# Half-row matmul pairs for the scores and the maxima of a two-layer gated cross-attention kernel

## The chip, the cores and the metric

One Trainium2 chip, one of its cores. The metric is the device time of one execution in microseconds; a kernel's time is the median of its runs. Five engines work side by side, each through its own queue: TensorE (PE, with its weight loads shown as PEld), VectorE (DVE), ScalarE (ACT), GpSimd (POOL) and SyncE (SP, which only issues transfers). They meet at semaphores.

## The reference, cut to what matters

Two layers, each a gated cross-attention and a gated feed-forward. `x` is 16 batches of 256 rows of 256; the context has 77 rows for each batch; there are 16 heads of 16.

```python
x = x + tanh(g_xattn[0]) * _L0_xattn_ref(_layernorm(x), ctx_1024, mask_Bx1xSxS2_if1, ...)
x = x + tanh(g_ffn[0]) * _L0_ffn_ref(_layernorm(x), ...)      # 8 experts, 2 for each row
x = x + tanh(g_xattn[1]) * _L1_xattn_ref(_layernorm(x), ctx_1024, ctx_1024, ..., mask_1x1xSxS2_ik0)
x = x + tanh(g_ffn[1]) * _L1_ffn_ref(_layernorm(x), ...)      # Fourier: one matrix and a bias
# in both cross-attentions, for each head:
scores = jnp.where(mask, -1e9, einsum('bhqd,bhkd->bhqk', q, k))
out = einsum('bhqk,bhkd->bhqd', softmax(scores / 4), v)       # then the output projection
```

## The kernel before, in words

The program has three stages: attention of layer 0 with the routing to experts (its steps begin at about 43 us), the experts (about 335 to 932), and attention of layer 1 with the Fourier product (after that, to the end). The change touches the first and the third only.

Each attention stage walks over the 16 batches in steps (`steps`). A step `b` of TensorE does three batches' work: it finishes the attention of `b`, prepares the queries of the next one (`nx`) and projects, normalises and multiplies the one before (`pv`). The order on each engine is written out by hand in that engine's function `step`; every engine works through its list in order and waits where a semaphore is not yet high enough. The first step has no `pv` (tail), the last no `nx` (front); 14 of 16 have both.

For the scores, the keys of a batch stand in a block-diagonal table `kbd`: 128 rows (eight heads of 16 channels, for each of two halves `c` of the heads) by 8 x 77 = 616 columns. A product of 128 of these columns with the queries `qT` (128 rows by 256) gives the scores of 128 keys for all 256 queries. `CHUNKS` says where the five chunks of 128 columns begin; ten chunks in all are taken in five groups of two. Each chunk takes three products (`PASSES`: high and low parts in 16 bits) and one more that adds the mask and subtracts the row's maximum (`masked`, L1525, from `mhead` and `mrhs`). Scores alternate between two banks of PSUM, `b_s`.

`expo` (ScalarE, L796 and L797) takes the exponential of a group twice, in 32 and 16 bits; `w_low` (VectorE, L471, in the text a "halving" of the weights, as it splits them into a high and a low half) makes the low part as the difference; `values` (TensorE, L1572) multiplies both with the values.

The maxima come first, from the high parts alone: `top_scores` (L1502 and L1504) multiplies queries and keys of four heads into one of two banks, 308 columns, and adds the mask with a second product; `maxima` (VectorE, L1081) reduces it into `bm`; eight such pairs for each batch. When all eight are reduced, `t_mask` (L1510) transposes mask and maxima, ScalarE copies them into `mrhs` (`m_out`, L786), and the scores of that batch can begin.

Around them lie: `t_att` (transposition of the attended rows, L1441), `proj_o` (L1583, L1585), `residual` on VectorE (L1106, then the row statistics L1004 to L1007), the root on GpSimd (L645, L646), `renorm` (L1113), `h2_norm` on ScalarE, `t_h2`, and then the router's logits in layer 0 or the Fourier product in layer 1. `place` (from L1145) ranks the rows of an expert in layer 0. `q_low` (L1065) makes the low part of the queries. `spread` (L1545) lays out the values.

Of the kernel before, what the change touches and what calls it, by code (L numbers as in the profile page):

```python
# [49 lines left out]
CHUNKS = (0, P, 2 * P, 3 * P, ROWS - P)  # L50
NCH = len(CHUNKS)
GS = KC * NCH // 2
NW = 8
# [17 lines left out]
def head_pieces():  # L71

    done, found = 0, []
    for j, start in enumerate(CHUNKS):
        for hh in range(HC):
            r0, r1 = max(start, done, hh * S2), min(start + P, (hh + 1) * S2)
            if r0 < r1:
                found.append((j, hh, r0 - start, r0 - hh * S2, r1 - r0))
        done = start + P
    return found  # L80
# [59 lines left out]
def build(nc, a, out):  # L140
# [27 lines left out]
    with ExitStack() as ctx:  # L168
# [6 lines left out]
        bank = [ctx.enter_context(nc.psum_tensor(f"bank{i}", [P, 512], F32)) for i in range(8)]  # L175
        b_t, b_proj, b_small = bank[0], bank[1], bank[2]
        b_s, b_top, b_pv = bank[3:5], bank[5], bank[6:8]
# [254 lines left out]
        def a_place(g):  # L432

            return b_top[:, 0:4 * S2] if g % 2 == 0 else b_small[:, 0:4 * S2]
# [12 lines left out]
        def bulk_at(layer, n):  # L447
# [3 lines left out]
            if name[0] == "k":  # L451
# [5 lines left out]
                    vall[:, b0:b0 + 2, 0], vall[:, b0:b0 + 2, 1])  # L457

# [288 lines left out]
        def _(act):  # L747
# [41 lines left out]
            def expo(b, g):  # L789
# [6 lines left out]
                act.activation(pr32[:, slot], b_s[slot][:], ACT.Exp, scale=ROOT)  # L796
                act.activation(pr[:, g, 0], b_s[slot][:], ACT.Exp, scale=ROOT).then_inc(s.weights, 1)  # L797
# [31 lines left out]
            def step(b, front, tail, pre, ld):  # L829
                nx, pv = b.after(1), b.after(-1)  # L830
                if tail:
                    a_hi(pv)
                expo(b, 0)
                expo(b, 1)
                if front:
                    h_hi(nx)
                expo(b, 2)
                expo(b, 3)
                if front:
                    q_hi(nx)  # L840
# [6 lines left out]
                expo(b, 4)  # L847
# [153 lines left out]
        def _(dve):  # L1001
# [75 lines left out]
            def maxima(b, g):  # L1077
# [4 lines left out]
                                  a_place(g).rearrange("p (h k) -> p h k", h=4),  # L1082
# [94 lines left out]
            def step(b, front, tail, pre, ld):  # L1177
# [14 lines left out]
                if pre:  # L1192
                    pre_stats(b.after(2))
                if front:
                    q_low(nx)
                    maxima(nx, 0)
                    maxima(nx, 1)
                    maxima(nx, 2)
                    maxima(nx, 3)
                w_low(b, 3)  # L1200
                if front:
                    maxima(nx, 4)
                if pre:
                    pre_norm(b.after(2))
                if front:
                    maxima(nx, 5)
                w_low(b, 4)
                if front:
# [227 lines left out]
        def _(pe):  # L1436
# [54 lines left out]
            def top_scores(b, g):  # L1491

                t, q = g // 4, g % 4
                dst = a_place(g)
# [11 lines left out]

            def t_mask(b):
# [6 lines left out]
            def scores(b, g):  # L1514

                def keys(j):
                    c, start = (2 * g + j) // NCH, CHUNKS[(2 * g + j) % NCH]
                    for n, (ki, qi) in enumerate(PASSES):
                        pe.matmul(b_s[(b.par + g) % 2][:, j * S:(j + 1) * S],  # L1519
                                  kbd[:, b.par, ki, c].rearrange("p h k -> p (h k)")[:, start:start + P],  # L1520
                                  qT[:, b.par, qi, c], start=n == 0, stop=False)

                def masked(j):
                    c, start = (2 * g + j) // NCH, CHUNKS[(2 * g + j) % NCH]
                    return pe.matmul(b_s[(b.par + g) % 2][:, j * S:(j + 1) * S],  # L1525
                                     mhead[:].rearrange("p h k -> p (h k)")[
                                         :, c * ROWS + start:c * ROWS + start + P],
                                     mrhs[:], start=False, stop=True)

                if g == 0:  # L1530
                    pe.wait_ge(s.queries_low, b.n + 1)
# [362 lines left out]
```

## Time and profile before

| | us |
|---|---|
| median of 3 runs | 1261.42 (1260.57 to 1262.33) |
| the profiled execution | 1261.12 |
| its span, from the first to the last instruction | 1259.6 |
| TensorE busy | 1161.3 (92%) |
| VectorE busy | 888.5 (71%) |
| ScalarE busy | 569.9 (45%) |
| GpSimd busy | 265.5 (21%) |

Busy times are sums over one execution. A TensorE product is pipelined: one lasts longer than the distance between the starts of two, so its share says that the engine had work, not that it was at its peak. In a timeline row the first number is the start in us from the start of the span, the second how long the instruction (or a merged row of equal ones, xN) took; what stands in brackets at the end is how long the engine was idle before it and who ended that.

### The profile page before, as it was taken

What the parts mean: (1) busy time and instruction counts of PE and PEld (TensorE: products, weight loads), DVE (VectorE), ACT (ScalarE), POOL (GpSimd) and SP (SyncE); (2) the same over time, 40 slices, a digit from 0 to 9 for tenths busy, and PEclk for the clock granted to TensorE, in tenths of its full rate; (3) what the DMA queues carried; (4) which work ended last, traced back from release to release, by engine and by line L of the source; (5) the groups of instructions that cost most, each with busy time, mean ns of one, the idle gap of its engine ahead of it and who ended that gap; (6) DMA issues with size and microseconds to landing.
All of it is one profiled execution on the core that took longest, in us unless ns stands there. A gap on an engine that the chain in (4) does not pass through costs nothing.

```text
span 1259.6 us, 35134 instructions
## 1 busy us (share of the span) xinstructions
PE 1161.3 (92%) x11815; PEld 969.2 (77%) x11816; DVE 888.5 (71%) x2695; ACT 569.9 (45%) x1187; POOL 265.5 (21%) x374
## 2 busy tenths in 40 slices
PE   5899999998699998999998999999998999999996
PEld 3688888886588887887886878888876778777784
DVE  4688888896475764856656667675566888878873
ACT  4566666675232422424224242422234656665653
POOL 6034444444210000000000000000003344444410
PEclk9999999998799999999998999999999999999998
DMA  9544444446350221212311212100013232222310
GB/s 278 212 138 151 147 149 149 147 139 211 114 163 31 68 93 40 84 62 64 96 39 60 92 60 91 43 30 30 26 52 90 67 93 79 85 82 84 92 31 26
DMA packets 82735, 119.34 MB, mean 95 GB/s; under 512 B 27325, under 2 KB 52557, under 8 KB 80588
## 3 DMA queue, kind: packets, MB, share of 16 engines
q1 hardware_dynamic: 64172, 60.32, 15.7%
q0 software_dynamic: 12848, 49.05, 12.0%
q10 hardware_dynamic: 5616, 8.78, 1.9%
q8 instruction: 46, 0.75, 0.3%
q14 instruction: 53, 0.43, 0.1%
HBM read 63.81 MB, written 47.58 MB: 88 GB/s over the span
## 4 chain that ended last, share of the span: by engine, by line
PE 76%; DVE 9%; issue 6%; ACT 3%; SPq 2%; ACTq 2%; DMA 1%; POOL 0%; DVEq 0%; POOLq 0%
PE bank L1758 27%; PE bank L1771 14%; PE bank L1585 7%; PE bank L1519 5%; PE bank L1441 5%; PE bank L1461 3%; PE bank L1572 3%; PE bank L1502 3%; PE bank L1504 2%; PE bank L1525 2%; PE bank L1596 1%; PE bank L1583 1%; PE bank L1487 1%; PE bank L1545 1%; DVE bm L1081 1%
## 5 line engine op out<-in xcount | busy, mean ns | idle before, releaser
L1758 PE MATMUL bank<-tiles,we 128*128 128x256 f16 (+1 forms) x3744 | 396.6, 260 | 11.8 <-issue 10.9
L1758 PEld LDWEIGHTS bank<-tiles,we 128*128 128x128 f16 x3744 | 326.5, 99 | 55.5 <-issue 21.7
L935 ACT ACTIVATE tiles<-bank 128x256 f32<-128x256 f32 (+1 forms) x312 | 109.5, 354 | 344.1 <-PE bank L1758 324.6
L1771 PE MATMUL bank<-we,tiles 128*128 128x256 f16 x1608 | 226.0, 275 | 19.7 <-DVE tiles L1372 18.8
L1368 DVE SCALAR_TENSOR_TENSOR tiles<-bank,tiles 128x256 f32<-128x256 f32 (+1 forms) x312 | 120.2, 385 | 171.8 <-ACT tiles L935 167.3
L1771 PEld LDWEIGHTS bank<-we,tiles 128*128 128x128 f16 x1608 | 148.8, 98 | 57.9 <-DVE tiles L1372 32.7
L1519 PE MATMUL bank<-qT,kbd 128*128 128x256 f16 x960 | 150.2, 274 | 3.0 <-issue 2.0
L1081 DVE TENSOR_REDUCE bm<-bank 128x4 bf16<-128x308 f32 x256 | 116.8, 474 | 24.8 <-PE bank L1504 16.4
L1374 DVE TENSOR_TENSOR tiles<-tiles 128x256 f16<-128x256 f32 (+1 forms) x312 | 121.1, 388 | 12.1 <-DVE tiles L1372 1.7
L471 DVE TENSOR_TENSOR pr<-pr 128x512 f16<-128x512 f32 x160 | 108.3, 681 | 18.5 <-ACT pr L797 15.6
L1519 PEld LDWEIGHTS bank<-qT,kbd 128*128 128x128 f16 x960 | 92.1, 98 | 20.2 <-issue 3.3
L796 ACT ACTIVATE pr<-bank 128x512 f32<-128x512 f32 x160 | 95.9, 600 | 18.1 <-PE bank L1525 11.9
L1372 DVE CAST tiles<-tiles 128x256 f16<-128x256 f32 (+1 forms) x312 | 85.7, 275 | 24.4
L797 ACT ACTIVATE pr<-bank 128x512 f16<-128x512 f32 x160 | 96.7, 604 | 0.0
L1525 PE MATMUL bank<-mrhs,mhead 112*128 112x256 bf16 x320 | 88.2, 276 | 2.7
L417 POOL TENSOR_TENSOR cell<-cell 1x1 f32<-1x1 f32 x61 | 18.2, 299 | 330.2 <-DMA expert_out<-tiles 171.0
L1502 PE MATMUL bank<-kbd,qT 128*128 128x308 f16 x256 | 75.2, 297 | 10.7 <-DVE bm L1081 5.3
L1572 PEld LDWEIGHTS bank<-vbd,pr 128*128 128x128 f16 x1920 | 68.9, 96 | 8.1 <-DVE pr L471 0.4
L1504 PE MATMUL bank<-bm,identb 128*128 128x308 bf16 x256 | 75.0, 297 | 0.0
L662 POOL DMA_INDIRECT expert_in<-h,slot x64 | 69.4, 1085 | 20.9 <-issue 16.8
L1572 PE MATMUL bank<-vbd,pr 128*128 128x34 f16 (+1 forms) x1920 | 73.4, 181 | 0.3 <-DVE pr L471 0.3
L672 POOL DMA_INDIRECT yg<-expert_out,slot x64 | 67.3, 1051 | 17.4 <-issue 17.4
(197 smaller groups left out, 1651.7 us busy)
## 6 DMA issues: line engine op xcount, KB each, us to landing
expert_out<-zeros SPq DMA_DIRECT2D x16, 896.0 KB
wes<-in_guT POOLq DMA_DIRECT2D x9, 1024.0 KB, 5.1
tiles<-expert_in SPq DMA_DIRECT2D x29, 256.0 KB, 2.7
pr<-in_guT POOLq DMA_DIRECT2D x7, 1024.0 KB, 5.1
yg<-in_dnT POOLq DMA_DIRECT2D x7, 1024.0 KB, 6.8
expert_out<-tiles ACTq DMA_DIRECT2D x28, 256.0 KB, 2.0
expert_in<-zeros POOLq DMA_DIRECT2D x8, 640.0 KB, 13.0
xin<-in_x SPq DMA_DIRECT2D x16, 256.0 KB, 3.0
```

What stands on the lines that cost most here:

```text
L471: eng.tensor_tensor(pr[:, g, 1], pr32[:, (b.par + g) % 2], pr[:, g, 0], ALU.subtract).then_inc(low_done(b, g)[0], 1)
L935: act.activation(ge[:, fc % 2, 0:n * P], bank[1 + fc % 3][:, 0:n * P], ACT.Gelu, scale=INV).then_inc(s.gelu, 1)
L1081: dve.tensor_reduce(bm[:, t, MROW + 4 * q:MROW + 4 * q + 4], a_place(g).rearrange("p (h k) -> p h k", h=4), AX, ALU.max).then_inc(s.maxima, 1)
L1368: dve.scalar_tensor_tensor(a32[:, fc % 2, 0:q], bank[1 + fc % 3][:, S:S + q], INV, ge[:, fc % 2, 0:q], ALU.mult, ALU.mult).then_inc(s.prod ...
L1374: dve.tensor_tensor(act16[:, fc % 4, 1, 0:q], a32[:, fc % 2, 0:q], act16[:, fc % 4, 0, 0:q], ALU.subtract).then_inc(s.activation, 1)
L1502: pe.matmul(dst, qT[:, b.par, 0, q // 2, t * P:(t + 1) * P], kbd[:, b.par, 0, q // 2, 4 * (q % 2):4 * (q % 2) + 4], start=True, stop=False)
L1504: pe.matmul(dst, identb[:], bm[:, t, 0:S2].unsqueeze(1).to_broadcast([P, 4, S2]), start=False, stop=True).then_inc(s.top_scores, 1)
L1519: pe.matmul(b_s[(b.par + g) % 2][:, j * S:(j + 1) * S], kbd[:, b.par, ki, c].rearrange("p h k -> p (h k)")[:, start:start + P], qT[:, b.pa ...
L1525: return pe.matmul(b_s[(b.par + g) % 2][:, j * S:(j + 1) * S], mhead[:].rearrange("p h k -> p (h k)")[:, c * ROWS + start:c * ROWS + start ...
L1572: last = pe.matmul(dst, pr[:, g, pi, j * S + t * P:j * S + (t + 1) * P], vbd[:, b.par, c, vi, n0:n1].rearrange("p n d -> p (n d)"), start= ...
L1758: last = pe.matmul(bank[1 + fc % 3][:, half * S:half * S + w * P], gate_up[:, par, c, i, col:col + P], xT[:, j, c, 0:w * P], start=n == 0, ...
L1771: last = pe.matmul(bank[4 + t][:, 0:D], act16[:, fc % 4, i, t * P:(t + 1) * P], we[:, par, 2, j, fc * D:(fc + 1) * D], start=fc == 0 and n ...
```

## The change

The scores. Where a chunk holds no more than four of the eight heads, only 64 of the 128 rows of `kbd` are not zero. `CHUNKS` is laid out anew so that chunks 0 and 1 need rows 0 to 63 alone, chunks 2 and 3 rows 64 to 127, and the fifth (`REST`) both. The `REST` chunks of both halves form the first group (`scores_rest`, whole rows as before). The other eight are multiplied in pairs: one product with rows 0 to 63, one with rows 64 to 127, into two banks of two groups; the mask products (whole rows) come ahead of them and open the accumulation. PSUM is now four tensors of two banks, and a group of scores lies in a pair of banks (`score_place`).

The maxima. `top_pair` does two of the old `top_scores`: two mask products (whole rows), then two products of 64 rows each, into two banks. Four banks are used in turn (`a_place`).

The orders. On TensorE the first pair of products of the maxima now waits for all exponentials of the batch and each pair stands behind a group of values; on VectorE groups 0 and 1 of the weights are halved ahead of the residual, groups 3 and 4 ahead of the maxima; on ScalarE the first exponential stands ahead of the copy of the attended rows, and the last ahead of the queries.

```diff
-CHUNKS = (0, P, 2 * P, 3 * P, ROWS - P)
+REST = 4
+CHUNKS = (0, P, ROWS - 2 * P, ROWS - P, (ROWS - P) // 2)
...
+GROUPS = (((0, REST), (1, REST)), ((0, 0), (0, 1)), ((0, 2), (0, 3)), ((1, 0), (1, 1)), ((1, 2), (1, 3)))
...
+        def a_place(b, g):
+
+            if isinstance(b.i, int) and b.i == 0:
+                return bank[(5, 2)[g % 2]][:, 0:4 * S2]
+            return bank[(5, 2, 3, 4)[g % 4]][:, 0:4 * S2]
...
+        def score_place(g, j):
+
+            if g == 0:
+                return bank[3][:, j * S:(j + 1) * S]
+            return banks[(0, 2, 3, 1, 2)[g]][:, j, 0:S]
...
+            def top_pair(b, k):
+
+                t, c = k // KC, k % KC
+                if k == 0:
+                    pe.wait_ge(s.queries_high, b.n + 1)
+                    pe.wait_ge(s_kbd[b.par], 16 * HC * (b.half + 1))
+                    pe.wait_ge(s.mask_ready, b.n)
+                elif k > 1:
+                    pe.wait_ge(s.maxima, b.n * GP + 2 * (k - 1))
+                for u in range(2):
+                    pe.matmul(a_place(b, 2 * k + u), identb[:],
+                              bm[:, t, 0:S2].unsqueeze(1).to_broadcast([P, 4, S2]), start=True, stop=False)
+                for u in range(2):
+                    rows64 = slice(u * 64, (u + 1) * 64)
+                    last = pe.matmul(a_place(b, 2 * k + u), qT[rows64, b.par, 0, c, t * P:(t + 1) * P],
+                                     kbd[rows64, b.par, 0, c, 4 * u:4 * u + 4], start=False, stop=True)
+                    last.then_inc(s.top_scores, 1)
...
+            def scores(b, c):
+
+                g = 1 + 2 * c
+                if c == 0:
+                    if isinstance(b.i, int) and b.i == 0:
+                        pe.wait_ge(s.bulk_low, NU * (b.layer + 1))
+                else:
+                    pe.wait_ge(s.weights, b.n * GS + 2)
                 for j in range(2):
+                    for u in range(2):
+                        masked(g + u, j, True)
+                for j in range(2):
+                    for n, (ki, qi) in enumerate(PASSES):
+                        for u in range(2):
+                            rows64 = slice(u * 64, (u + 1) * 64)
+                            last = pe.matmul(score_place(g + u, j), score_keys(b, ki, c, 2 * u + j),
+                                             qT[rows64, b.par, qi, c], start=False, stop=n == 2)
+                            if j == 1 and n == 2:
+                                last.then_inc(s.scores, 1)
...
                 w_low(b, 0)
+                w_low(b, 1)
                 if tail:
                     residual(pv)
-                w_low(b, 1)
                 w_low(b, 2)
```

How this moves the instructions, in the second and third step of layer 0. TensorE, from the first scores of a batch (key products L1519, after the change L1568 and L1590; mask products L1525, L1559) to the output projection of the batch before (L1583, L1633); `cst,att` is `t_att`. Before:

```order
L1519 MATMUL bank<-qT,kbd 128x256 [waits keys_diagonal_odd,queries_low]
L1519 MATMUL bank<-qT,kbd 128x256 x2
L1525 MATMUL bank<-mrhs,mhead 128x256 [waits mask_ready]
L1519 MATMUL bank<-qT,kbd 128x256 x3
L1525 MATMUL bank<-mrhs,mhead 128x256
L1441 MATMUL bank<-cst,att 128x128 [waits attended,values_spread]
L1441 MATMUL bank<-cst,att 128x128 x3
L1519 MATMUL bank<-qT,kbd 128x256 x3
L1525 MATMUL bank<-mrhs,mhead 128x256
L1519 MATMUL bank<-qT,kbd 128x256 x3
L1525 MATMUL bank<-mrhs,mhead 128x256
L1583 MATMUL bank<-brows,oneb 128x256 [waits attended_high,bias_rows_in]
```

After:

```order
L1568 MATMUL bank<-qT,kbd 128x256 [waits keys_diagonal_odd,queries_low]
L1568 MATMUL bank<-qT,kbd 128x256 x2
L1559 MATMUL bank<-mrhs,mhead 128x256 [waits mask_ready]
L1568 MATMUL bank<-qT,kbd 128x256 x3
L1559 MATMUL bank<-mrhs,mhead 128x256
L1458 MATMUL bank<-cst,att 128x128 [waits attended]
L1458 MATMUL bank<-cst,att 128x128 x3
L1559 MATMUL bank<-mrhs,mhead 128x256 x4
L1590 MATMUL bank<-qT,kbd 128x256 x12
L1633 MATMUL bank<-brows,oneb 128x256 [waits attended_high,bias_rows_in]
```

Behind `t_att` there stood one group of scores (two chunks); now there stand two groups at once, four mask products and then twelve products of 64 rows (L1590; a row shows the size of what is written, not how many rows are multiplied).

TensorE again, the end of a step, to the transposition of the mask (L1510, L1545); L1502 and L1504 are the products of the maxima before, L1534 (mask) and L1538 (64 rows) after; L1572 and L1622 are the weighted values, `vall,places` is the spread. Before:

```order
L1502 MATMUL bank<-kbd,qT 128x308 [waits maxima]
L1504 MATMUL bank<-bm,identb 128x308
L1572 MATMUL bank<-vbd,pr 128x51 [waits weights_low]
L1572 MATMUL bank<-vbd,pr 128x51 x5
L1572 MATMUL bank<-vbd,pr 128x34 x6
L1502 MATMUL bank<-kbd,qT 128x308 [waits maxima]
L1504 MATMUL bank<-bm,identb 128x308
L1545 MATMUL bank<-vall,places 128x32 x12
L1572 MATMUL bank<-vbd,pr 128x51 [waits weights_low]
L1572 MATMUL bank<-vbd,pr 128x51 x5
L1572 MATMUL bank<-vbd,pr 128x34 x6
L1510 MATMUL bank<-identb,bm 112x128 [waits maxima]
```

After:

```order
L1622 MATMUL bank<-vbd,pr 128x51 [waits weights_low]
L1622 MATMUL bank<-vbd,pr 128x51 x5
L1622 MATMUL bank<-vbd,pr 128x34 x6
L1534 MATMUL bank<-bm,identb 128x308 [waits maxima]
L1534 MATMUL bank<-bm,identb 128x308
L1538 MATMUL bank<-kbd,qT 128x308 x2
L1598 MATMUL bank<-vall,places 128x32 x12
L1545 MATMUL bank<-identb,bm 112x128 [waits maxima]
```

Before, the spread and the last group of values stood between the last single product of the maxima and the mask's transposition; now the last two products of the maxima stand together behind the last group of values, and only the spread is left between them and the transposition.

VectorE, from the first halving of a batch's weights (L471, L488) over the residual (L1106, L1125) to `renorm` (L1113, L1132). Before:

```order
L471 TENSOR_TENSOR pr<-pr 128x512 [waits weights,mask_step]
L1106 SCALAR_TENSOR_TENSOR x<-bank,tgs,xb 128x512 [waits base_odd,attention_out]
L1004 BN_STATS st<-x 128x6 [waits row_update]
L1005 BN_STATS st<-x 128x6
L1006 BN_AGGR mv<-st 128x2 [waits stats_after_step]
L1007 BN_AGGR mv<-st 128x2
L471 TENSOR_TENSOR pr<-pr 128x512 [waits weights] x2
L1145 TENSOR_TENSOR rank<-bank,carry 128x16 [waits prefix]
...
L1155 COPY slots<-slot 128x4 [waits place_step]
L1113 SCALAR_TENSOR_TENSOR nr<-mv,rstd 128x2 [waits root_after]
```

After:

```order
L488 TENSOR_TENSOR pr<-pr 128x512 [waits weights,mask_step]
L488 TENSOR_TENSOR pr<-pr 128x512 [waits weights]
L1125 SCALAR_TENSOR_TENSOR x<-bank,tgs,xb 128x512 [waits base_odd,attention_out]
L1023 BN_STATS st<-x 128x6 [waits row_update]
L1024 BN_STATS st<-x 128x6
L1025 BN_AGGR mv<-st 128x2 [waits stats_after_step]
L1026 BN_AGGR mv<-st 128x2
L488 TENSOR_TENSOR pr<-pr 128x512 [waits weights]
L1164 TENSOR_TENSOR rank<-bank,carry 128x16 [waits prefix]
...
L1174 COPY slots<-slot 128x4 [waits place_step]
L1132 SCALAR_TENSOR_TENSOR nr<-mv,rstd 128x2 [waits root_after]
```

One halving moved from behind the residual to the front of it, so one instead of two stands between the variance (the last BN_AGGR) and the small multiply that waits for GpSimd's root. From L1145 to L1155 (L1164 to L1174) the ranking of an expert's rows lies there in layer 0.

## Rows read from the trace of the kernel before

**Rows 1.** The page, the chain that ended last, by engine.
```profile
PE 76%; DVE 9%; issue 6%; ACT 3%; SPq 2%; ACTq 2%; DMA 1%; POOL 0%; DVEq 0%; POOLq 0%
```
**Rows 2.** Busy time by stage: eight steps of layer 0, ten of layer 1.
```profile
core 0: us, PE busy (x) PEld busy (x) DVE busy (x) ACT busy (x) POOL busy (x), PEclk, DMA share, GB/s
108.60:238.90 130.30, 127.46 (x1501) 106.58 (x1498) 114.97 (x488) 85.71 (x169) 59.88 (x88) 1.00 0.46 147
...
1036.90:1209.70 172.80, 168.44 (x1860) 138.44 (x1860) 139.03 (x388) 106.93 (x211) 70.35 (x104) 1.00 0.28 81
```
**Rows 3.** The page, groups: the key products (busy us, mean ns | idle before).
```profile
L1519 PE MATMUL bank<-qT,kbd 128*128 128x256 f16 x960 | 150.2, 274 | 3.0 <-issue 2.0
```
**Rows 4.** Timeline of TensorE, the start of a step of layer 1.
```profile
1036.85 0.32 PE L1510 MATMUL bank<-identb,bm 128*112 128x128 bf16 x2
...
1037.01 0.49 PE L1519 MATMUL bank<-qT,kbd 128*128 128x256 f16 x3
```
**Rows 5.** Timeline of TensorE and VectorE, the end of the same step.
```profile
1046.31 0.16 DVE L1113 SCALAR_TENSOR_TENSOR nr<-mv,rstd 128x2 f32<-128x2 f32 x1 [0.89 <-POOL rstd L646]
...
1047.37 0.66 DVE L1065 SCALAR_TENSOR_TENSOR qT<-bank,qT 128x512 f16<-128x512 f32 x1
...
1049.31 0.60 PE L1441 MATMUL bank<-cst,h 128*128 128x128 f32 x4
...
1049.91 0.68 DVE L471 TENSOR_TENSOR pr<-pr 128x512 f16<-128x512 f32 x1
...
1050.50 0.47 DVE L1081 TENSOR_REDUCE bm<-bank 128x4 bf16<-128x308 f32 x1
...
1051.18 0.48 DVE L1081 TENSOR_REDUCE bm<-bank 128x4 bf16<-128x308 f32 x1
...
1051.57 0.68 DVE L471 TENSOR_TENSOR pr<-pr 128x512 f16<-128x512 f32 x1
...
1053.04 1.04 DVE L1081 TENSOR_REDUCE bm<-bank 128x4 bf16<-128x308 f32 x2 [0.78 <-PE bank L1504]
...
1053.27 0.29 PE L1504 MATMUL bank<-bm,identb 128*128 128x308 bf16 x1
...
1053.40 0.45 PE L1545 MATMUL bank<-vall,places 77*128 x12
...
1053.71 0.46 PE L1572 MATMUL bank<-vbd,pr 128*128 128x51 f16 x12
...
1054.13 0.32 PE L1510 MATMUL bank<-identb,bm 128*112 128x128 bf16 x2
```
**Rows 6.** Timeline of TensorE, around the two-column transpositions ahead of layer 1.
```profile
955.77 0.65 PE L1441 MATMUL bank<-cst,h 128*128 128x128 f32 x4 [1.66 <-ACT h L759]
...
956.35 0.09 PEld L1808 LDWEIGHTS bank<-identb,nfb 128*2 128x2 bf16 x2 [0.17 <-issue]
956.35 0.27 PE L1808 MATMUL bank<-identb,nfb 128*2 128x128 bf16 x2
...
956.56 0.30 PE L1485 MATMUL bank<-brows,oneb 128*77 128x256 f16 x1
```
**Rows 7.** Timeline of VectorE in a step of layer 0, and GpSimd's root in it.
```profile
178.81 0.75 DVE L1106 SCALAR_TENSOR_TENSOR x<-bank,tgs,xb 128x512 f32<-128x512 f32 x1 [0.27 <-PE bank L1585]
...
180.48 0.15 DVE L1007 BATCH_NORM_AGGREGATE mv<-st 128x2 f32<-128x6 f32 x1
180.55 1.46 DVE L471 TENSOR_TENSOR pr<-pr 128x512 f16<-128x512 f32 x2
...
183.19 0.15 DVE L1113 SCALAR_TENSOR_TENSOR nr<-mv,rstd 128x2 f32<-128x2 f32 x1
...
182.15 0.72 POOL L646 TENSOR_TENSOR rstd<-ve,mhalf 128x2 f32<-128x2 f32 x1
```
**Rows 8.** Timeline of the first step: its first scores and the last bulk products' low parts.
```profile
46.53 0.27 PE L1525 MATMUL bank<-mrhs,mhead 112*128 112x256 bf16 x1
...
46.80 1.28 DVE L1075 SCALAR_TENSOR_TENSOR vall<-bank,vall 77x512 f16<-77x512 f32 x2 [1.64 <-ACT vall L803]
```

More of the change, by code:

```diff
@@ L71, in head_pieces @@
 def head_pieces():
-    done, found = 0, []
+    found = []
     for j, start in enumerate(CHUNKS):
+        first, end = (2 * P, ROWS - 2 * P) if j == REST else (start, start + P)
         for hh in range(HC):
-            r0, r1 = max(start, done, hh * S2), min(start + P, (hh + 1) * S2)
+            r0, r1 = max(first, hh * S2), min(end, (hh + 1) * S2)
             if r0 < r1:
                 found.append((j, hh, r0 - start, r0 - hh * S2, r1 - r0))
-        done = start + P
     return found
@@ L846, in step @@
                     tail_out(pv)
-                expo(b, 4)
                 if pre:
@@ new lines, in score_keys, with masked @@
+            def score_keys(b, ki, c, chunk):
+                flat = kbd[:, b.par, ki, c].rearrange("p h k -> p (h k)")[:, CHUNKS[chunk]:CHUNKS[chunk] + P]
+                return flat if chunk == REST else flat[chunk // 2 * 64:chunk // 2 * 64 + 64]
+            def masked(g, j, start):
+                c, chunk = GROUPS[g][j]
+                first = c * ROWS + CHUNKS[chunk]
+                keys = mhead[:].rearrange("p h k -> p (h k)")[:, first:first + P]
+                return pe.matmul(score_place(g, j), keys, mrhs[:], start=start, stop=not start)
@@ new lines, in scores_rest @@
+            def scores_rest(b):
+                pe.wait_ge(s.queries_low, b.n + 1)
+                pe.wait_ge(s_kbd[b.par], 16 * HC * (b.half + 1))
+                for j in range(2):
+                    c = GROUPS[0][j][0]
+                    for n, (ki, qi) in enumerate(PASSES):
+                        pe.matmul(score_place(0, j), score_keys(b, ki, c, REST), qT[:, b.par, qi, c],
+                                  start=n == 0, stop=False)
+                    if j == 0:
+                        pe.wait_ge(s.mask_ready, b.n + 1)
+                    last = masked(0, j, False)
+                last.then_inc(s.scores, 1)
@@ new lines, in scores @@
+            def scores(b, c):
[5 more added lines that the diff above has]
+                    pe.wait_ge(s.weights, b.n * GS + 2)
+                for j in range(2):
+                    for u in range(2):
+                        masked(g + u, j, True)
+                for j in range(2):
+                    for n, (ki, qi) in enumerate(PASSES):
[4 more added lines that the diff above has]
+                            if j == 1 and n == 2:
+                                last.then_inc(s.scores, 1)
@@ L1627, in step @@
                 if front:
-                    if not tail:
-                        pe.wait_ge(s.values_spread, KC * b.n + 2)
+                    pe.wait_ge(s.values_spread, KC * b.n + 2)
                     t_h(nx)
-                scores(b, 2)
-                scores(b, 3)
+                scores(b, 1)
                 ranked = b.layer == 0 and not (isinstance(b.i, int) and b.i < 2)
@@ L1641, in step @@
                     proj_q(nx)
-                scores(b, 4)
                 if ranked:
```

97 lines of the change are left out of this document (35 added, 62 removed).

## The prediction

> **What bounds the kernel now.** I read the chain that ended last first: TensorE holds 76% of it, VectorE 9% [rows 1]. The expert stage in the middle is untouched, so the question is whether TensorE also sets the pace in the two attention stages. The busy time by stage says nearly: in eight steps of layer 0 it is busy 127.46 of 130.30 us, in ten of layer 1 168.44 of 172.80, both at a granted clock of 1.00 (the 2.4 GHz level) [rows 2]. VectorE is close behind in layer 0 (114.97 of 130.30) and not in layer 1 (139.03 of 172.80) [rows 2]. A busy TensorE is a pipelined one, so I take its prices from start to start. Three key products take 0.49 us in all and one 0.27, so one costs (0.49 - 0.27) / 2 = 0.11 us [rows 3, 4]. A product of 308 columns costs 0.13 (1053.27 to 1053.40), and twelve small ones with their weight loads 0.31 (1053.40 to 1053.71) [rows 5]. A step of layer 1 is 17.28 us, from one transposition of the mask to the next (1036.85 to 1054.13) [rows 4, 5]; one of layer 0 is 130.30 / 8 = 16.3 [rows 2].
>
> **The change on TensorE.** Each step had 30 key products (960 in 32 steps [rows 3]). 24 become half-row ones in 12 pairs. If the two of a pair run side by side at the price of one, 12 x 0.11 = 1.32 us goes. The eight key products of the maxima become four pairs: 4 x 0.13 = 0.52. The mask products and the weighted values keep their number.
>
> No half-row product is in this trace, so a pair is bounded by 0.11 (full overlap) and 0.22 (none). I take 0.11: the twelve small products show that a product and its weight load can be issued every 0.31 / 12 = 0.026 us, so issuing two fits easily into 0.11 [rows 5]. The Trainium skill (TensorE: Matmul & The Clock Gate, "Measured speedup vs the span model") reports 3.07 times for four row tiles; by that ratio a pair would take 4 / 3.07 = 1.3 products and the result would be about 1272, an estimate from that page. No run here shows it.
>
> Going from whole rows to half rows and back may cost something. There is one place like it: the two transpositions of L1808 have two output columns and stand between ordinary products. The last of four transpositions before them began at 955.77 + 0.65 - 0.27 = 956.15; at 0.11 each (0.60 for four, one 0.27 [rows 5]) the next could start at 956.26 and did at 956.35, with the weight load idle for 0.17 [rows 6]. Behind them, two of 128 columns (half of 0.11 each) should free the engine at 956.46, and the next product began at 956.56 [rows 6]. So 0.09 in, 0.10 out. The Trainium skill (TensorEngine Tiling (Array Packing), "Key Properties") says that changing the tiling mode drains the TensorE while changing the tile does not; the trace agrees with 0.09 and 0.10. If there were no such drain, the result would be that of the third rival below. I take 0.10 for a change; the bounds are 0 (that place might be a wait's own issue time) and 0.2 (the idle weight load, 0.17, and a little).
>
> A step has two blocks of score pairs and four of maxima pairs, so 12 changes: +1.2. TensorE's own work thus falls by 1.32 + 0.52 - 1.2 = **0.64 us per step**, a third of what the pairs save.
>
> **The change in the waits.** *End of the step.* The mask is transposed after the last reduction of the maxima. Now the last product starts at 1053.27, ends its turn at 1053.40, its reduction starts 0.20 later (1053.04 + 1.04 - 0.48 = 1053.60) and the transposition begins 0.05 after its end; the spread of the values and the last weighted values fill that time (1053.71 + 0.31 = 1054.02), so TensorE loses 0.11 [rows 5]. Afterwards the last *two* products end together and only the spread stands behind them. Two reductions in a row follow each other by 0.39 (1051.18 to 1051.57) [rows 5]: 0.20 + 0.39 + 0.48 + 0.05 = 1.12 us, covered by a mode change and the spread, 0.10 + 0.31. The wait is 0.71, so **+0.60**. Behind it in TensorE's queue stand the first scores of the next batch, for which ScalarE's exponentials wait, so nothing hides it.
>
> *Third pair of maxima.* It waits for the first two reductions, which now stand behind the halvings of groups 3 and 4. In layer 1 the small multiply after the residual runs at 1046.31, 9.46 after the mask [rows 4, 5]. The residual comes after a second halving, which I put at 0.3 later (between 0 and one halving, 0.6). From there to the maxima stand the statistics, 1.06 (1046.31 to 1047.37), two halvings of 0.60 (1049.91 to 1050.50), and 0.39 + 0.48 + 0.05: 9.76 + 1.06 + 1.20 + 0.92 = 12.94 [rows 5]. TensorE reached the turn of the normalised rows at 12.46 (1049.31) [rows 4, 5]; now less 1.32, plus four changes 0.40, less four old products 4 x 0.26, plus two new blocks 2 x (0.26 + 0.13 + 0.20), plus a group of values 0.31, gives 11.99; the turn (0.44) and another group bring it to 12.74. It waits 0.20. **Layer 1: -0.64 + 0.60 + 0.20 = +0.2 per step.**
>
> *Layer 0* I count on VectorE. Halving group 1 ahead of the residual fills the gap of 0.27 there [rows 7]. But the residual's variance leaves at 180.63 and GpSimd returns the root at 182.87, 2.24 later; until then VectorE had two halvings and the ranking (to 183.19), now one halving and the ranking: 0.60 + (183.19 - 182.01 = 1.18) = 1.78 [rows 7]. So it waits about 0.5 for GpSimd, and -0.27 + 0.5 is **+0.2 per step**. TensorE's count agrees: -0.64 + 0.60 and 0.2 for the third pair.
>
> *The end steps.* The first scores of the program now wait for the last bulk product's low part, done at 46.80 + 1.28 = 48.08; the first group of scores is over by 46.64 [rows 8]. That costs up to 1.4 less 0.64 once. The last step of each layer has no maxima: it saves up to 1.32 - 0.4 = 0.92, of which I count half. Together 0.
>
> **The sum.** Two times 14 full steps: 28 x 0.2 = 5.6 us on the profiled execution's 1261.1, which is within 0.3 of the median of 1261.4. **1267 us**, 0.4% slower; its own range is 1262 to 1276, for the third pair's wait and the pair's price are soft.
>
> **The rivals.**
> 1. *TensorE alone sets the pace* (faster). If the reductions keep up and neither wait appears, each step gains the whole 0.64: 28 x 0.64 = 18, 1243 us. For it: 97% busy and 76% of the chain [rows 1, 2]. Against: two reductions in a row need 0.39 each and only 0.41 covers the chain of 1.12. It decides if the wait at the mask's transposition stays near the 0.11 of now.
> 2. *No overlap.* A pair costs two products, so the twelve changes come on top of unchanged work: +1.84 on TensorE, about 0.3 of which falls into waits in layer 1 and more in layer 0: 14 x (1.7 + 1.1) = 39, 1300 us. Against: the issue rate of 0.026.
> 3. *Mode changes free.* TensorE saves 1.84, but waits at the third pair (+0.2 and +0.8, as it comes 8 changes sooner) and at the mask (+0.70): -0.14 in layer 1; layer 0 stays at VectorE's pace, +0.1. No change: 1261. Against: 0.09 and 0.10 in rows 6.
> 4. *Mode changes at 0.2.* Another 1.2 on TensorE; what the waits don't swallow is 1.0 in layer 1 and 0.5 in layer 0, with 0.2 already included: 14 x 1.5 = 21, 1282 us.
>
> **How the numbers follow.** My forecast has 51%, rivals 1 to 4 have 11, 10, 17 and 11%. A measurement of this kernel tells apart about 0.2%, 2.5 us (1258.9 to 1263.9 is no change). Faster: rival 1 and 3 points of rival 3, 14%. No change: 11 points of rival 3 and 6 of the forecast, whose low edge reaches there, 17%. Slower: the rest, 69%. The range 1255 to 1285 holds the forecast and rivals 3 and 4 and leaves out rivals 1 and 2 but for their near edges, so about 2 in 10.
>
> **What would show it.** In the changed profile: six pairs of score products from first to last in about 0.6 us, not 1.2; TensorE's weight load idle some 0.1 to 0.2 ahead of each block of half rows and behind it; the mask's transposition waiting 0.6 to 0.8 for the reductions; in layer 0 the small multiply after the residual waiting about 0.5 for GpSimd; steps of 16.4 to 16.5 and 17.4 to 17.5 us. Wrong would be the forecast if the first two stand but the wait for the reductions is missing (rival 1), or if the pairs take twice as long (rival 2).

## The result and the profile after

| | before | after |
|---|---|---|
| median in the common comparison, 8 runs each | 1261.9 us | 1268.96 us (1265.56 to 1271.88) |
| the profiled execution | 1261.1 us | 1267.9 us |
| its span | 1259.6 us | 1266.3 us |

The ratio is 1.0057, with a 95% interval of 1.0044 to 1.0070: 0.6% slower, some 7 us. The forecast of 1267 is 2 us off. How the time came about is another matter, and the two attention stages show it. Here are the busy times by stretch in the changed kernel, eight steps of layer 0 and twelve of layer 1 (columns as in [rows 2]):

```profile
109.90:246.60 136.70, 130.72 (x1496) 97.02 (x1496) 113.66 (x490) 86.15 (x169) 58.44 (x89) 0.93 0.44 140
993.50:1198.30 204.80, 194.24 (x2232) 140.77 (x2232) 161.51 (x464) 129.08 (x252) 85.45 (x126) 1.00 0.29 85
```

In layer 1 a step is now 204.80 / 12 = 17.07 us against 17.28: shorter. In layer 0 it is 136.70 / 8 = 17.1 against 16.3: longer, and the granted clock of TensorE, 1.00 before [rows 2], is 0.93. From the first transposition of the mask to the sixteenth, layer 0 took 255.6 us (244.1 before), layer 1 254.1 (256.2). The whole loss lies in layer 0.

TensorE at the end of a step of layer 1, in the changed kernel's timeline:

```profile
1046.60 0.60 PE L1559 MATMUL bank<-mrhs,mhead 112*128 112x256 bf16 x4
1047.14 0.83 PE L1590 MATMUL bank<-qT,kbd 64*128 64x256 f16 x12
1047.90 0.28 PE L1633 MATMUL bank<-brows,oneb 128*128 128x256 f16 x1
...
1056.68 0.46 PE L1622 MATMUL bank<-vbd,pr 128*128 128x34 f16 x12
1056.99 0.43 PE L1534 MATMUL bank<-bm,identb 128*128 128x308 bf16 x2
1057.35 0.30 PE L1538 MATMUL bank<-kbd,qT 64*128 64x308 f16 x2
...
1059.54 0.46 PE L1622 MATMUL bank<-vbd,pr 128*128 128x51 f16 x12
1059.85 0.42 PE L1534 MATMUL bank<-bm,identb 128*128 128x308 bf16 x2
1060.20 0.30 PE L1538 MATMUL bank<-kbd,qT 64*128 64x308 f16 x2
1060.44 0.47 PE L1598 MATMUL bank<-vall,places 77*128 x12
1061.46 0.32 PE L1545 MATMUL bank<-identb,bm 128*112 128x128 bf16 x2 [0.55 <-DVE bm L1100]
```

Twelve half-row products and the change back take 1047.14 to 1047.90, 0.76 us: six times 0.11 and 0.10. The change into them: the fourth mask product starts at 1046.60 + 0.60 - 0.27 = 1046.93, the first pair 0.21 later, again 0.11 and 0.10. The third pair of maxima (1056.99) follows the values at once. The mask's transposition starts at 1061.46, while the spread ahead of it was over at 1060.44 + 0.31 = 1060.75: a wait of 0.71 (the 0.55 in the row counts from the spread's modelled end).

The same end of a step in layer 0 in stretches (the granted clock is the third column from the right):

```profile
124.00:126.00 2.00, 1.49 (x31) 0.99 (x30) 1.36 (x6) 1.28 (x3) 1.69 (x2) 1.00 0.48 151
126.00:127.00 1.00, 0.57 (x4) 0.37 (x5) 0.97 (x5) 0.41 (x2) 0.70 (x1) 0.90 0.43 139
127.00:130.00 3.00, 3.00 (x16) 2.25 (x14) 2.41 (x22) 1.17 (x3) 0.26 (x1) 0.50 0.17 53
130.00:131.00 1.00, 1.00 (x14) 0.50 (x12) 0.71 (x2) 0.40 (x1) 0.00 (x0) 0.90 0.00 0
131.00:133.00 2.00, 2.00 (x13) 1.63 (x12) 0.61 (x1) 1.72 (x4) 0.00 (x0) 1.00 0.00 0
```

TensorE waits for the reductions, transposes the mask (126.05), and soon after runs at 0.50 for some 3.4 us (0.2 + 3.0 + 0.2 in these rows), the 1.2 GHz level, before 1.00 comes back. Ten of layer 0's steps begin so and take 16.9 to 17.9 us; the three in its middle that don't take 16.0 to 16.1.

VectorE and GpSimd in a step of layer 0 of the changed kernel that begins at full clock; these answer to [rows 7]:

```profile
115.42 0.75 DVE L1125 SCALAR_TENSOR_TENSOR x<-bank,tgs,xb 128x512 f32<-128x512 f32 x1 [0.37 <-PE bank L1635]
...
117.10 0.15 DVE L1026 BATCH_NORM_AGGREGATE mv<-st 128x2 f32<-128x6 f32 x1
117.17 0.66 DVE L488 TENSOR_TENSOR pr<-pr 128x512 f16<-128x512 f32 x1
...
119.00 0.15 DVE L1132 SCALAR_TENSOR_TENSOR nr<-mv,rstd 128x2 f32<-128x2 f32 x1
...
125.13 0.86 DVE L1100 TENSOR_REDUCE bm<-bank 128x4 bf16<-128x308 f32 x2 [0.64 <-issue]
```
```profile
117.94 0.19 POOL L662 TENSOR_SCALAR ve<-mv 128x2 f32<-128x2 f32 x1
118.21 0.72 POOL L663 TENSOR_TENSOR rstd<-ve,mhalf 128x2 f32<-128x2 f32 x1
```

Even with two halvings in front, the residual waits 0.37 for the attention's projection. The small multiply (119.00) does not wait for GpSimd: the root is back at 118.21 + 0.72 = 118.93, 1.68 after the variance and not 2.24. GpSimd's multiply (L662) took 0.19, as the one halving left was over (117.17 + 0.66 = 117.83) when it began; before, it ran beside two halvings and took 0.74, a row of before that belongs to [rows 7]:

```profile
181.32 0.74 POOL L645 TENSOR_SCALAR ve<-mv 128x2 f32<-128x2 f32 x1
```

VectorE also idles 0.64 ahead of the last two reductions, because their products stand behind the logits and the last values in TensorE's queue.

### The profile page after: what moved, and what is told of

It is laid out like the page before. It is cut to its first block, busy times and chain, and to the rows that moved or that the text cites. A ratio compares the mean times of both kernels' runs of the same rounds, so it can differ in the third digit from the quotient of the medians.

```text
span 1266.3 us, 35031 instructions
## 1 busy us (share of the span) xinstructions
PE 1155.9 (91%) x11815; PEld 917.6 (72%) x11816; DVE 879.8 (69%) x2695; ACT 571.5 (45%) x1187; POOL 259.9 (21%) x374
## 4 chain that ended last, share of the span: by engine, by line
PE 80%; DVE 7%; issue 5%; ACT 3%; SPq 2%; ACTq 2%; DMA 1%; POOL 0%; DVEq 0%; POOLq 0%
PE bank L1799 26%; PE bank L1812 14%; PE bank L1635 7%; PE bank L1458 5%; PE bank L1478 4%; PE bank L1622 3%; PE bank L1590 3%; PE bank L1559 3%; PE bank L1534 2%; PE bank L1538 2%; DVE bm L1100 2%; PE bank L1633 1%; PE bank L1568 1%; PE bank L1646 1%; PE bank L1504 1%
## 5 line engine op out<-in xcount | busy, mean ns | idle before, releaser
L1100 DVE TENSOR_REDUCE bm<-bank 128x4 bf16<-128x308 f32 x256 | 109.9, 471 | 35.2 <-PE bank L1538 31.0
L488 DVE TENSOR_TENSOR pr<-pr 128x512 f16<-128x512 f32 x160 | 104.8, 677 | 23.5 <-ACT pr L815 21.9
L420 POOL TENSOR_TENSOR cell<-cell 1x1 f32<-1x1 f32 x61 | 25.4, 417 | 340.0 <-DMA expert_out<-tiles 171.1
L1622 PEld LDWEIGHTS bank<-vbd,pr 128*128 128x128 f16 x1920 | 64.6, 97 | 9.1 <-DVE pr L488 0.5
L1622 PE MATMUL bank<-vbd,pr 128*128 128x34 f16 (+1 forms) x1920 | 69.1, 181 | 0.4 <-DVE pr L488 0.4
L679 POOL DMA_INDIRECT expert_in<-h,slot x64 | 63.7, 995 | 20.5 <-issue 16.8
L1559 PE MATMUL bank<-mrhs,mhead 112*128 112x256 bf16 x320 | 63.4, 300 | 4.4 <-DVE vall L1094 1.3
L656 POOL DMA_DIRECT2D wes<-in_guT x9 | 5.1, 562 | 297.0 <-DVE we L1374 287.3
L1635 PE MATMUL bank<-wat,aT 128*128 128x256 f32 x256 | 65.9, 388 | 0.0
L689 POOL DMA_INDIRECT yg<-expert_out,slot x64 | 62.0, 969 | 17.4 <-issue 17.4
L1478 PE MATMUL bank<-hT,wat 128*128 128x256 f32 x256 | 63.6, 384 | 0.2 <-ACT hT L767 0.2
L662 POOL TENSOR_SCALAR ve<-mv 128x2 f32<-128x2 f32 x64 | 25.9, 405 | 169.6 <-DVE mv L1026 166.9
## 6 DMA issues: line engine op xcount, KB each, us to landing
expert_in<-zeros POOLq DMA_DIRECT2D x8, 640.0 KB, 12.7
```

The source lines that it names most:

```text
L488: eng.tensor_tensor(pr[:, g, 1], pr32[:, (b.par + g) % 2], pr[:, g, 0], ALU.subtract).then_inc(low_done(b, g)[0], 1)
L1100: dve.tensor_reduce(bm[:, t, MROW + 4 * q:MROW + 4 * q + 4], a_place(b, g).rearrange("p (h k) -> p h k", h=4), AX, ALU.max).then_inc(s.max ...
L1478: last = pe.matmul(b_proj[:, m * S:(m + 1) * S], whole[:, c, m * P:(m + 1) * P], hT[:, c], start=c == 0 and not b.layer, stop=c == KC - 1)
L1559: return pe.matmul(score_place(g, j), keys, mrhs[:], start=start, stop=not start)
L1622: last = pe.matmul(dst, pr[:, g, pi, j * S + t * P:j * S + (t + 1) * P], vbd[:, b.par, c, vi, n0:n1].rearrange("p n d -> p (n d)"), start= ...
L1635: last = pe.matmul(b_proj[:, t * D:(t + 1) * D], lhs[:, c, t * P:(t + 1) * P], weight[:, c], start=False, stop=c == KC - 1)
```

## The experiments

Four theories. *Order* (the prediction's, for layer 0): the halving moved ahead of the residual delays the root and with it the step. *Clock*: the wait ahead of the mask's transposition by itself lets the clock fall. *Half-row*: the half-row products by themselves do. *Joint*: it takes both. Each kernel starts from the changed one unless it says otherwise; ratios are against the kernel before on the same chip, with 95% intervals; the other columns come from one profiled execution each. "Steps" is the time from the first transposition of the mask in a layer to its last, 15 steps.

| kernel | median us | ratio to before | steps layer 0 | steps layer 1 | clock, eight steps of layer 0 |
|---|---|---|---|---|---|
| before | | 1 | 244.1 | 256.2 | 1.00 |
| after | 1268.96 | 1.0057 (1.0044 to 1.0070) | 255.6 | 254.1 | 0.93 |
| e1_cover | 1258.52 | 0.9985 (0.9968 to 1.0002) | 242.9 | 252.8 | 0.99 |
| e2_fill | 1258.63 | 0.9987 (0.9972 to 1.0002) | 246.5 | 254.3 | 1.00 |
| e3_order | 1281.24 | 1.0169 (1.0147 to 1.0190) | 255.7 | 265.0 | 0.99 |
| e4_maxima_whole | 1253.75 | 0.9940 (0.9918 to 0.9962) | 244.1 | 251.7 | 0.97 |
| e5_all_whole | 1268.55 | 1.0062 (1.0038 to 1.0085) | 245.7 | 262.4 | 1.00 |
| e6_cover_maxima | 1245.66 | 0.9894 (0.9873 to 0.9916) | 236.1 | 251.7 | 1.00 |
| e7_fill_maxima | 1250.30 | 0.9917 (0.9895 to 0.9939) | 239.9 | 252.5 | 1.00 |
| e8_scores_whole | 1280.45 | 1.0168 (1.0143 to 1.0192) | 256.4 | 267.4 | 0.96 |
| e9_split_gather | 1240.48 | 0.9844 (0.9820 to 0.9868) | 236.0 | 246.4 | 1.00 |
| e10_cover_all_whole | 1256.26 | 0.9972 (0.9956 to 0.9988) | 241.8 | 258.1 | 1.00 |
| e11_before_order | 1261.06 | 1.0017 (1.0003 to 1.0032) | 244.0 | 255.4 | 1.00 |

### Products in the wait: e2_fill

```diff
+                    pe.wait_ge(s.maxima, GP * nx.n + 6)
+                    for _ in range(9):
+                        pe.matmul(bank[2][:, 4 * S2:6 * S2], identb[:],
+                                  bm[:, 0, 0:S2].unsqueeze(1).to_broadcast([P, 2, S2]), start=True, stop=True)
                     t_mask(nx)
```

> Nine extra products of 154 columns (0.58 us at full clock, their output read by nobody) stand in the wait ahead of the mask's transposition; all waits stay where they are. Clock theory: layer 0's granted clock is 1.00, its steps are all 16.0 to 16.3, layer 1 unchanged: 1269 less some 13, about 1256. Half-row theory and order theory: the clock and the step times stay as they are, 1267 to 1271, or some us more if the extra products delay the transposition.

Its eight steps of layer 0:

```profile
108.40:238.30 129.90, 126.29 (x1571) 95.43 (x1569) 113.17 (x490) 86.69 (x169) 58.44 (x89) 1.00 0.46 147
```

Nine products that nobody reads made the kernel 0.7% faster (1.0057 to 0.9987, about 8.8 us). The transposition begins no earlier for them, layer 1 is unchanged, and the clock in these steps is 1.00. The other executions agree: over the whole program the granted clock was 0.961 to 0.965 in those of the changed kernel, 0.974 to 0.978 in the twelve of e2, and 0.976 to 0.980 in those of the kernel before beside them. So the clock's falls in layer 0 cost about 9 us, more than the whole loss; without them the change is 1.6 us faster than before, which the interval does not tell from nothing. e2 fills the wait and adds products in one; no run adds them elsewhere, so which of the two holds the clock up is not shown.

### Half rows taken away: e5_all_whole, e4_maxima_whole, e8_scores_whole

All three keep the new order, places and waits. `e4` does the first edit, `e8` the second, `e5` both:

```diff
-                    last = pe.matmul(a_place(b, 2 * k + u), qT[rows64, b.par, 0, c, t * P:(t + 1) * P],
-                                     kbd[rows64, b.par, 0, c, 4 * u:4 * u + 4], start=False, stop=True)
+                    last = pe.matmul(a_place(b, 2 * k + u), qT[:, b.par, 0, c, t * P:(t + 1) * P],
+                                     kbd[:, b.par, 0, c, 4 * u:4 * u + 4], start=False, stop=True)
...
-                return flat if chunk == REST else flat[chunk // 2 * 64:chunk // 2 * 64 + 64]
+                return flat
...
-                                             qT[rows64, b.par, qi, c], start=False, stop=n == 2)
+                                             qT[:, b.par, qi, c], start=False, stop=n == 2)
```

> Scores and maxima both use all 128 rows, with everything else (order of the work, places, VectorE's order) as in the changed kernel: 16 pairs lose 1.84 us and 12 mode changes give back 1.14, so TensorE has 0.70 us more in each step. Clock theory: the wait ahead of the mask's transposition and the half-clock stretches of layer 0 stay; 1269 plus 30 times 0.7, about 1290. Half-row theory: layer 0's clock is 1.00; about 1277. Order theory: as the clock theory in time, but no half-clock stretches are needed for it.

> The products of the maxima use all 128 rows again (one after the other, 0.13 each more), in the new order; the scores stay in pairs. By the rows, a step loses the 0.52 us of four pairs and gains 0.76 us of eight mode changes: 0.24 off TensorE in each of 30 steps. If TensorE's time reaches the end of the step: 1269 less 7, about 1262. If the wait for VectorE's maxima takes it up (the last pair is done 0.03 earlier in each pair's case): within 0.2% of the changed kernel, about 1268. Clock theory: layer 0 keeps its half-clock stretches, since the wait stays. Half-row theory: they get fewer.

> The other half of the four cases: whole-row products for the scores, pairs for the maxima. By the rows TensorE has 0.24 us more in a step than with whole rows for both (eight mode changes cost 0.76, four pairs save 0.52): 1268.5 plus 30 times 0.24, about 1276, and layer 1's steps are 17.85 against 17.62. Joint theory on the clock: pairs of maxima are the products nearest to the uncovered wait, so layer 0's granted clock lies below 1.00, and 3 to 8 us come on top. Half-row theory by count of products: eight half-row products of 32 are left, the clock stays at 0.99 to 1.00.

Eight steps of layer 0 in e5, and the end of one of them; then the eight steps in e4, and in e8:

```profile
109.30:238.90 129.60, 123.71 (x1497) 106.68 (x1497) 113.85 (x490) 85.87 (x168) 58.37 (x89) 1.00 0.45 148
```
```profile
140.72 0.46 PE L1596 MATMUL bank<-vall,places 77*128 x12
141.71 0.32 PE L1544 MATMUL bank<-identb,bm 128*112 128x128 bf16 x2 [0.53 <-DVE bm L1100]
```
```profile
106.70:236.30 129.60, 122.22 (x1496) 97.99 (x1496) 113.32 (x490) 86.45 (x169) 58.34 (x89) 0.97 0.46 148
```
```profile
108.70:245.40 136.70, 130.75 (x1496) 104.61 (x1496) 113.71 (x489) 85.86 (x168) 58.35 (x89) 0.96 0.44 140
```

The wait of e5 is the same (0.53), and the clock stays at 1.00 (0.973 to 0.980 over the whole program in its seven executions): the clock theory, which I held first, falls. With half-row products for one of the two, a few steps fall in the profiled execution (two of eight in e4, three in e8); with both, six of the eight.

The four cases also price the parts, in layer 1, where the clock is 1.00 in the steps used. A full step there is 17.29 before, 17.62 in e5, 17.97 in e8, 17.08 after. So the new order with its wait costs 0.33; half rows for the maxima cost another 0.35; half rows for the scores take 0.89 off. From the maxima, eight changes are 0.35 + 4 x 0.13 = 0.87, 0.11 each; from the scores, four are 12 x 0.11 - 0.89 = 0.43, again 0.11 each. For a pair of its own a change in and a change out cost more than it saves. Whole-row maxima (e4) are 15 us faster than the change by the ratios; I had expected 7. Layer 0's steps are 11.4 us shorter in all, 15 x 0.35 = 5 of it by the price and the rest with fewer falls of the clock; layer 1's are 2.4 shorter where 5 were due, for a reason that e6 shows below.

### The order on VectorE: e3_order, e11_before_order

e3 takes the moved halving back; e11 makes that move alone in the kernel before (its edit is this one reversed).

```diff
-                w_low(b, 1)
                 if tail:
                     residual(pv)
+                w_low(b, 1)
```

> Only VectorE's order is undone: the second halving goes back behind the residual. Order theory (the prediction's: ahead of the residual the second halving delays the chain to GpSimd's root by 0.5 us in layer 0): layer 0's steps are 0.2 shorter, 1269 less 3, about 1266. Rival (VectorE waits 0.4 us for the attention's projection ahead of the residual even with two halvings in front, so the move fills a wait): with one halving in front the wait is about 1.0 us, the work behind it is up to 0.65 later, layer 0's and layer 1's steps are 0.2 to 0.5 longer, 1275 to 1284.

> The kernel before with one part of the change alone: VectorE's second halving ahead of the residual. Order theory (the prediction's step for layer 0): 0.2 more in each step of layer 0, 1261 plus 3, about 1264. Rival (it fills VectorE's wait for the attention's projection, 0.27 in layer 0 and 0.6 in layer 1, and what follows comes earlier): no loss; since TensorE is busy 97% of the step before, it can give back at most the 0.1 ahead of the mask's transposition and the small waits, 1255 to 1261.

In e3, VectorE in layer 0 and TensorE in layer 1:

```profile
115.58 0.75 DVE L1125 SCALAR_TENSOR_TENSOR x<-bank,tgs,xb 128x512 f32<-128x512 f32 x1 [0.98 <-PE bank L1635]
```
```profile
1075.76 0.42 PE L1534 MATMUL bank<-bm,identb 128*128 128x308 bf16 x2 [0.78 <-ACT qT L797]
```

The order theory falls. With one halving in front the residual's wait grows from 0.37 to 0.98, and in layer 1 the first pair of maxima waits 0.78 for ScalarE; the kernel is 1.1% slower than the change. In the kernel before the same move does next to nothing (layer 0's steps 244.0 against 244.1, layer 1's 0.05 shorter each; the ratio of 1.0017 says slower by 0.4 to 4 us, its profile faster). The move is needed only together with the rest.

e3 also limits the joint theory. It has the half rows and a wait of 0.55, and only one step of layer 0's eight falls in its profile. Which steps fall is not settled.

### The wait covered: e1_cover, e10_cover_all_whole, e6_cover_maxima, e7_fill_maxima

```diff
-                values(b, 4)
                 if front:
                     top_pair(nx, 3)
+                values(b, 4)
+                if front:
```

> The products of the values of group 4 go behind the fourth pair of maxima, so that 0.6 us of them and the spread stand between the last maxima's products and the mask's transposition. Clock theory (the 0.70 us wait ahead of the transposition, after a stretch of small products, lets the clock fall to 1.2 GHz in layer 0): the wait goes, VectorE's gap of 0.64 us ahead of the last two maxima goes with it, and the granted clock of layer 0's steps is 1.00 again; 30 steps by some 0.6 give 18 us and the clock some 12, together about 1239 us. Half-row theory (the half-row products themselves lower the clock): the clock stays near 0.93 in layer 0, only the wait goes, about 1251. Order theory (of the prediction: VectorE and GpSimd's root after the moved halving set the step): VectorE meets its next wait in place of this one, about 1265 with layer 0's steps no shorter.

> No half-row products at all, with the values of group 4 behind the fourth pair: what the half-row scores are worth once the wait is covered. By TensorE's rows a step has 0.94 us more than with half-row scores (12 pairs at 0.11 less four mode changes at 0.095); against whole rows without the cover it loses up to 0.53. If TensorE paces both layers: 1245.7 plus 28, 1274. If the cover's gain is had in full: 1268.5 less 30 times 0.45, about 1255, with layer 1 at the 17.1 that the gathers set and layer 0 near 15.8. Clock 1.00 in layer 0 by the joint theory.

> Both edits that gained: the values of group 4 behind the fourth pair of maxima, and whole-row products for the maxima. Joint theory (the clock falls only where half-row products and the uncovered wait come together): layer 0's clock is 1.00. If the two gains add up: whole rows for the maxima take 15 us off the changed kernel and the cover 10, less some 5 that both take from the clock, about 1248. Rival (another engine takes up what TensorE gains, as ScalarE did for the queries' projection in layer 1 with the cover alone): within 0.2% of whole-row maxima alone, about 1253.

> Whole-row products for the maxima, and the nine extra products in the wait ahead of the mask's transposition. Joint theory: layer 0's clock goes from 0.97 to 1.00, three fewer half-clock steps of 1.5 us in 15: whole-row maxima's 1254 less 4, about 1250. If the extra products only take time: 1254 or above, with the clock as it was.

e1 is that edit alone, e10 with whole rows everywhere, e6 with whole rows for the maxima; e7 is e2 and e4 together. The cover gives 9 us with all half rows, 11 with none, 6 with half-row scores (differences of ratios); the fill of e7 gives 3 over e4, with the clock at 1.00, though their intervals overlap. Once the wait is covered, the half-row scores are worth e10 less e6, 10 us and not the 28 of TensorE's work alone.

The profile of e1 is its fastest execution of twelve, with a granted clock of 0.978 over the whole program; the other eleven have 0.967 to 0.975, between the changed kernel and the one before. So with half rows everywhere the cover takes away only a part of the falls, though the wait in its full steps' rows is 0.25 at most; the one fall among its eight steps stands behind a wait too short for a bracket. This limits the joint theory from the other side.

In e1's profile layer 0's steps are 12.7 us shorter in all, where 9 for the wait and 12 for the clock were expected; layer 1's are 252.8 us against 254.1, not 245. In e6 layer 1's steps start at 16.1 to 16.6 and settle at 17.0 to 17.3. These rows of e6 say why, VectorE first, then GpSimd:

```profile
1071.29 0.75 DVE L1113 TENSOR_TENSOR att<-bank,rden 128x256 f32<-128x256 f32 x2
1073.52 0.17 DVE L1032 COPY wcur<-wtok 128x4 f32 x1 [1.48 <-DMA yg<-expert_out,slot]
```
```profile
1065.53 0.69 POOL L663 TENSOR_TENSOR rstd<-ve,mhalf 128x2 f32<-128x2 f32 x1
1066.19 0.18 POOL L420 TENSOR_TENSOR cell<-cell 1x1 f32<-1x1 f32 x1
1066.53 1.03 POOL L689 DMA_INDIRECT yg<-expert_out,slot  x1 [0.16 <-issue]
1067.87 0.95 POOL L689 DMA_INDIRECT yg<-expert_out,slot  x1 [0.31 <-issue]
1069.13 0.95 POOL L689 DMA_INDIRECT yg<-expert_out,slot  x1 [0.30 <-issue]
1070.38 0.95 POOL L689 DMA_INDIRECT yg<-expert_out,slot  x1 [0.30 <-issue]
```

GpSimd makes two roots and then issues four gathers of the experts' rows, 1.25 to 1.34 us apart; VectorE waits 1.48 for them, then comes to the halvings and the residual, whose variance GpSimd waits for. That ring, not TensorE, now sets layer 1's step in e6. So the 10 us above may be held down by it; no run has whole rows with the ring opened.

### The ring opened: e9_split_gather

On e6, two of the four gathers go ahead of the roots, into GpSimd's idle time:

```diff
+                if ld and b.layer == 1:
+                    gather(b.after(3), (0,))
                 if tail:
                     ln_root(1, s.root_after, s.variance_after, pv)
                 if pre:
                     root(b.after(2))
                 if ld and b.layer == 1:
-                    gather(b.after(3))
+                    gather(b.after(3), (1,))
```

> On top of cover and whole-row maxima: in layer 1 GpSimd issues two of the four gathers of the experts' rows at the step's start, ahead of its roots, and the other two behind them. If layer 1 is now paced by the loop over GpSimd (roots, then four gathers of 1.26 us, then VectorE's wait of 1.5 us for the gathered rows, then the step's halvings, residual and the next roots): the wait goes, layer 1's steps fall from 17.1 to 16.4 as in its first steps, 1246 less 8 to 10, about 1237. If the wait for the gathers is covered by something else that ends as late: within 0.2% of 1246.

The same place on VectorE in e9:

```profile
1069.57 0.76 DVE L1115 TENSOR_TENSOR att<-bank,rden 128x256 f32<-128x256 f32 x2
1070.24 0.16 DVE L1034 COPY wcur<-wtok 128x4 f32 x1
```

The wait is gone, layer 1's steps settle at 16.5 to 16.7, and at 1240.5 us it is the shortest time here, 1.6% below before. The gain over e6 is 5 to 6 us (0.9894 to 0.9844; layer 1's steps 251.7 to 246.4), less than the 8 to 10 expected.

## Why the prediction was right or wrong

The number came out within 2 us by luck: several of the steps that led to it failed, and the largest loss was not among its terms.

**Pairs at the price of one: right.** 0.11 us for each of the six, from start to start; the second product of a pair starts 3 ns after the first. The Trainium skill (TensorE: Matmul & The Clock Gate, "Measured speedup vs the span model") puts the span of such products at one product's duration plus about 4 ns for each further tile, and the trace agrees. The 3.07 times that it gives for four row tiles, 1.3 products for a pair by that ratio, an estimate from the page, did not carry over to two tiles of 64 rows.

**A change of mode at 0.10: right.** 0.10 by the rows, 0.11 by e5, e8 and after. That the change drains the engine, as the Trainium skill says (TensorEngine Tiling (Array Packing), "Key Properties"), agrees with that. What I did not draw from my own price is that the maxima's pairs lose: 0.52 saved, 0.80 paid.

**The wait at the mask's transposition: right**, 0.71 forecast and measured. I did not look for what else it might do.

**The third pair's wait of 0.20: wrong.** It does not wait in the step shown: the first two reductions are over 12.30 after the mask (1044.39), and TensorE comes there at 12.60. The residual did start 0.30 later, as I had put it: 5.67 after the mask, and 5.37 before. But GpSimd's root came back 0.55 sooner than I carried over from before, since its multiply took 0.19 and not 0.74. The same step of layer 1 before, then after:

```profile
1042.22 0.75 DVE L1106 SCALAR_TENSOR_TENSOR x<-bank,tgs,xb 128x512 f32<-128x512 f32 x1 [0.46 <-PE bank L1585]
...
1044.74 0.74 POOL L645 TENSOR_SCALAR ve<-mv 128x2 f32<-128x2 f32 x1
```
```profile
1050.06 0.75 DVE L1125 SCALAR_TENSOR_TENSOR x<-bank,tgs,xb 128x512 f32<-128x512 f32 x1
...
1052.58 0.19 POOL L662 TENSOR_SCALAR ve<-mv 128x2 f32<-128x2 f32 x1
...
1053.60 0.16 DVE L1132 SCALAR_TENSOR_TENSOR nr<-mv,rstd 128x2 f32<-128x2 f32 x1 [1.14 <-POOL rstd L663]
```

So the small multiply comes 9.21 after the mask (9.46 + 0.30 - 0.55) instead of the 9.76 assumed, and a step of layer 1 got 0.2 shorter where I had it 0.2 longer. My other two terms make -0.04; e11 shows 0.05 more from VectorE's order; and `t_att` starts 1.72 after the mask instead of 1.81, as TensorE's wait ahead of it fell from 0.30 to 0.20.

**Layer 0 on VectorE, +0.2: wrong, by the same term.** The wait of 0.5 for GpSimd is missing. I took 2.24 for the way to GpSimd and back from a place where its multiply took 0.74; behind one halving it took 0.19. At full clock the step is about as long as before, not 0.2 longer: 129.90 us for e2's eight steps against 130.30. (The three steps of the changed kernel that keep the clock, 16.0 to 16.1, are the shorter ones of a pair: e2's steps alternate between 16.0 and 16.4.)

**The end steps, together 0: near it in sum.** The first step of layer 0 took 1.1 more (17.00 against 15.91), the stretch between the two layers' steps 2.1 less (681.5 against 683.6) and the one behind the last 1.2 more (33.9 against 32.6), the latter two with stretches of low clock in them that I did not separate.

**The clock: wrong, and it decides.** Every price stood at the granted clock of 1.00 that both stages had before. In layer 0 it is 0.93, and that is the loss: some 9 us by e2, against a gain of at most about 2 from everything else. The forecast's 5.6 us were made of two terms that did not come, and a term that it did not have took their place. Rival 1 (TensorE sets the pace) was nearer to the mechanism of layer 1, but its condition, no wait at the mask, did not hold.

What stays open is why the clock falls in some steps. Shown is that e2's products in the wait keep it up in the eight steps, that taking the half rows away does too (e5), that neither a wait (e5) nor half rows (e2; e6 and e7 with those of the scores alone) suffice alone in these profiles, that both together do not always (e3), and that falls remain with the wait covered (e1). Layer 1 has the same wait and half rows, and its middle steps kept 1.00.

## What to carry to other kernels

Price a change of tiling mode against the run of products between two changes: six pairs in a row repay it, a single pair does not. When a change shortens the last producer of a step, look at what still covers the chain to its consumer, and move independent work there; then ask which ring of engines is next, since the gain stops at it. A duration read on GpSimd beside VectorE's work holds only while that work stands beside it. A granted clock of 1.00 before is no term to carry over when the change adds a wait on TensorE: leave a share of the chances for the lower level.

## What the runs showed of the hardware

- Two products of 64 rows each, into different banks, start together and cost what one does (0.11 us at 256 columns); a change between whole and half rows costs 0.10 to 0.11 us each way.
- The granted clock fell to 0.50 for about 3.4 us at waits of only 0.7 us, in ten of layer 0's 15 steps after the change and in none of them in e5, which has the same wait and whole rows; idle TensorE time filled with unread products was faster than idle time left empty (0.9987 against 1.0057 of the time before).
- GpSimd's multiply on 128 by 2 numbers took 0.53 to 0.74 us in the 30 places of the kernel before where a halving of VectorE ran beside it, and 0.19 in 33 of the 34 others.
